# Convolutions, gate and raw steps moved between the gelus of a layered state-space, expert and attention kernel

**Trace summary.** One profiled execution on the slowest core, in us unless ns is written; L12 is line 12 of the kernel. 1 busy time (PEld: TensorE's weight loads), 2 busy tenths in 40 slices (PEclk: granted clock), 3 DMA queues, 4 the chain that ended last, 5 costly groups with the idle time before them and its releaser, 6 DMA issues.

```text
span 1907.5 us, 21246 instructions
## 1 busy us (share of the span) xinstructions
PE 1525.2 (80%) x7346; PEld 978.1 (51%) x7346; DVE 1529.3 (80%) x2216; ACT 1292.8 (68%) x2333; POOL 350.9 (18%) x420
## 2 busy tenths in 40 slices
PE   6365267756787899878987899879987888999998
PEld 2121133533354656555564556545565656677776
DVE  3999999788998889889898989889898999523120
ACT  3535426762687768777878778767878776676866
POOL 0001001210022211222122121212222221222222
PEclk9575578977898999899998999899998999999999
DMA  3257645884388667957787658967778777643334
GB/s 91 58 121 143 140 98 101 171 160 88 75 168 155 114 130 153 178 108 135 142 177 140 121 111 169 177 113 133 141 152 155 137 144 141 124 78 67 67 73 83
DMA packets 86698, 240.06 MB, mean 126 GB/s; under 512 B 7565, under 2 KB 34240, under 8 KB 67520
## 3 DMA queue, kind: packets, MB, share of 16 engines
q0 software_dynamic: 58320, 223.37, 61.6%
q1 hardware_dynamic: 28272, 15.34, 2.8%
HBM read 11.14 MB, written 4.19 MB: 8 GB/s over the span
## 4 chain that ended last, share of the span: by engine, by line
PE 42%; DVE 24%; ACT 19%; issue 10%; DMA 5%; POOL 0%; ACTq 0%; POOLq 0%; DVEq 0%
PE ffn_bank L1338 15%; DVE hs L918 9%; PE ffn_bank L1350 7%; ACT wout_tmp L607 6%; DVE hs L908 5%; PE bc_bank L1350 4%; DVE hs L930 4%; PE prep_bank L1261 3%; ACT dA L571 3%; PE bc_bank L1298 2%; DMA ypost<-hs 2%; ACT L736 2%; PE bc_bank L1338 2%; PE side_bank L1310 1%; PE prep_bank L1278 1%
## 5 line engine op out<-in xcount | busy, mean ns | idle before, releaser
L1338 PE MATMUL ffn_bank<-fnT,w1s 128*128 128x512 f32 x928 | 492.0, 649 | 104.2 <-ACT hid L615 63.8
L918 DVE TENSOR_TENSOR_SCAN hs<-dA,hs 128x1024 f32<-128x1024 f32 x256 | 571.9, 2276 | 0.6 <-ACT dA L571 0.4
L1350 PEld LDWEIGHTS ffn_bank<-w2s,hid 128*128 128x128 f32 x3328 | 408.6, 194 | 32.2 <-issue 23.6
L1350 PE MATMUL ffn_bank<-w2s,hid 128*128 128x128 f32 x3328 | 409.1, 276 | 0.0
L615 ACT ACTIVATE hid<-ffn_bank 128x512 f32<-128x512 f32 x464 | 265.9, 598 | 166.2 <-PE ffn_bank L1338 165.1
L1298 PE MATMUL bc_bank<-bcs,sel 96*128 96x512 bf16 x512 | 218.3, 429 | 192.6 <-DVE hs L908 145.1
L1338 PEld LDWEIGHTS ffn_bank<-fnT,w1s 128*128 128x128 f32 x928 | 183.0, 206 | 314.7 <-issue 143.4
L930 DVE TENSOR_TENSOR hs<-hs,bc_bank 128x1024 f32<-128x1024 f32 x256 | 302.9, 1215 | 43.0 <-PE bc_bank L1298 42.2
L461 POOL DMA_DIRECT2D xres<-wout_tmp x256 | 242.5, 1027 | 453.4 <-ACT wout_tmp L607 418.9
L908 DVE TENSOR_TENSOR hs<-du,bc_bank 128x1024 f32<-128x1024 f32 x256 | 300.1, 1210 | 31.8 <-PE bc_bank L1298 30.8
L450 POOL DMA_DIRECT2D ypost<-hs x128 | 111.9, 874 | 1084.1 <-DVE hs L930 1069.9
(11 more groups left out here) (186 smaller groups left out, 1388.6 us busy)
## 6 DMA issues: line engine op xcount, KB each, us to landing
ypost<-hs POOLq DMA_DIRECT2D x128, 1024.0 KB, 7.1
xres<-wout_tmp POOLq DMA_DIRECT2D x256, 256.0 KB, 7.3
delta<-aux POOLq DMA_DIRECT2D x14, 1024.0 KB, 10.4
delta<-soft POOLq DMA_DIRECT2D x7, 1024.0 KB, 8.2
piX<-in_x SPq DMA_DIRECT2D x8, 512.0 KB, 4.2
xres<-in_x SPq DMA_DIRECT2D x8, 512.0 KB, 10.1
out<-xres SPq DMA_DIRECT2D x8, 512.0 KB, 3.2
w1s<-in_w SPq DMA_DIRECT2D x1, 1024.0 KB, 6.6
```

Of the source, the lines that this page charges most:

```text
L918: last = nc.vector.tensor_tensor_scan(h[:, dh, :], dA[j % 3][:, dh, :], h[:, dh, :], 0.0, ALU.mult, ALU.add)
L1338: nc.tensor.matmul(ffn_bank[bank][:, :], w1s[:, e, fc * P:(fc + 1) * P], fnT[f][:, th * BANK:(th + 1) * BANK], start=True, stop=True).then ...
L1350: last = nc.tensor.matmul(ffn_bank[bank][:, tb * C:(tb + 1) * C], hid[:, v, fc, tb * P:(tb + 1) * P], w2s[:, e, fc, :], start=(fc == 0), s ...
```

**Timings so far.**

| | before |
|---|---|
| time, median of 3 | 1907.17 us |
| the profiled execution's own time, and its span | 1909.2 us, 1907.5 us |
| PE (tensor engine) busy | 1525.2 us, 80% |
| DVE (vector engine) busy | 1529.3 us, 80% |
| ACT (scalar engine) busy | 1292.8 us, 68% |
| POOL (GpSimd) busy | 350.9 us, 18% |
| chain that ended last | PE 42%, DVE 24%, ACT 19%, issue 10%, DMA 5% |
| mean granted clock of the tensor engine, share of full speed | 0.9 |

**Task.**

```python
x = x + mamba(layernorm(x))      # x: 8 sequences of 1024 tokens, 128 channels
x = x + experts(layernorm(x))    # 8 experts, 2 chosen by token, exact gelu, 128 -> 256 -> 128
x = x + attention(layernorm(x))
x = x + experts(layernorm(x))

def mamba(x):                    # it adds its own input, too
    xi, z = split(norm(x) @ in_w.T)            # 256 inner channels each
    xs = silu(conv1d(xi, conv_w) + conv_b)     # 4 taps, causal, by channel
    xp = xs @ xproj_w.T                        # 1 + 16 + 16 columns: raw, B, C
    delta = softplus(xp[..., :1] * dt_w + dt_b)
    h_t = exp(delta * A) * h_(t-1) + delta * B * xs    # 16 states a channel
    y = sum_n(h * C) + xs * D
    return (y * silu(z)) @ out_w.T + x
```

**Modification.** Convolutions: the four products are issued in steps B1 and B2, and each result is kept with its bias (`keep_conv`) behind second products or between the next step's gelus; one silu over all of it follows in B3. Raw comes ahead of B and C in the order of `prep_bank`; its Abs and Relu are read one between each two pairs of gelus in A0 and A1. B and C are made and split in A1 to A3 instead of B3 to A0. The gate z is made, and its silu taken, in step B0 of the sequence's own round instead of A2 of the round before. The scale of y by D (`prep_end`) goes from A3 to between the gelus of the next B0, and the scale of x (`scale_x`) from the end of A3 to between its gelus. The diff, without its blank lines:

```diff
@@ -191,6 +191,7 @@
         xn_ready = sem("xn_ready")
         prep_full = sem("prep_full")
         prep_free = sem("prep_free")
+        conv_ready = sem("conv_ready")
         bc_hi = sem("bc_hi")
         bc_rest = sem("bc_rest")
         bc_mid = sem("bc_mid")
@@ -241,9 +242,9 @@
         P_CONV = TH
-        P_BC = P_CONV + DH * TH
-        P_RAW = P_BC + TH
-        P_Z = P_RAW + TH
+        P_RAW = P_CONV + DH * TH
+        P_BC = P_RAW + TH
+        P_Z = P_BC + TH
         PREP_USES = P_Z + DH * TH
         H_CONV, H_RAW, H_BC, H_Z = (2, 4, 3, 5), (6, 8), (7, 9), 10
@@ -496,12 +497,17 @@
                 nc.scalar.activation(xnT[:, PAD + th * BANK:PAD + (th + 1) * BANK], prep_bank[:, :],
                                      ACT.Identity, scale=gcol[:, 0:1], bias=bcol[:, 0:1]).then_inc(prep_free, 1)
-            def conv_silu(b, q, k):
+            def keep_conv(b, q, k):
                 dh, th = k // TH, k % TH
                 act.wait_ge(prep_full, PREP_USES * (b - 1) + P_CONV + k + 1)
-                nc.scalar.activation(ypost[q][:, dh, th * BANK:(th + 1) * BANK], prep_bank[:, :], ACT.Silu,
+                nc.scalar.activation(ypost[q][:, dh, th * BANK:(th + 1) * BANK], prep_bank[:, :], ACT.Identity,
                                      bias=convb[:, dh:dh + 1]).then_inc(prep_free, 1)
+
+            def conv_silu(b, q):
+
+                act.wait_ge(prep_free, 1 + PREP_USES * (b - 1) + P_RAW)
+                nc.scalar.activation(ypost[q][:, :, :], ypost[q][:, :, :], ACT.Silu).then_inc(conv_ready, 1)
             def z_silu(b, q, k):
                 dh, th = k // TH, k % TH
@@ -524,19 +530,20 @@
                 nc.scalar.activation(bcs[NBC:2 * NBC, q, th * BANK:(th + 1) * BANK], bc_source(b, th)[0:NBC, :],
                                      ACT.Copy).then_inc(bc_mid, 1)
-            def prep_raw(b, q, th):
+            def prep_raw(b, q, th, part):
                 cols = slice(th * BANK, (th + 1) * BANK)
-                act.wait_ge(prep_full, PREP_USES * (b - 1) + P_RAW + th + 1)
-                for dh in range(DH):
-                    nc.scalar.activation(soft[:, dh, cols], prep_bank[:, :], ACT.Abs,
-                                         scale=dtw[:, dh:dh + 1], bias=dtb[:, dh:dh + 1])
-                    last = nc.scalar.activation(delta[q][:, dh, cols], prep_bank[:, :], ACT.Relu,
-                                                scale=dtw[:, dh:dh + 1], bias=dtb[:, dh:dh + 1])
-                last.then_inc(prep_free, 1)
+                dh = part // 2
+                if part == 0:
+                    act.wait_ge(prep_full, PREP_USES * (b - 1) + P_RAW + th + 1)
+                last = nc.scalar.activation((soft if part % 2 == 0 else delta[q])[:, dh, cols], prep_bank[:, :],
+                                            ACT.Abs if part % 2 == 0 else ACT.Relu,
+                                            scale=dtw[:, dh:dh + 1], bias=dtb[:, dh:dh + 1])
+                if part == 2 * DH - 1:
+                    last.then_inc(prep_free, 1)
             def prep_soft(b, q):
-                act.wait_ge(prep_free, 1 + PREP_USES * (b - 1) + P_Z)
+                act.wait_ge(prep_free, 1 + PREP_USES * (b - 1) + P_BC)
                 nc.scalar.activation(soft[:, :, :], soft[:, :, :], ACT.Exp, scale=-1.0).then_inc(m_act, 1)
             def prep_log(b, i):
@@ -551,12 +558,12 @@
                 act.wait_ge(soft_one, b)
                 nc.scalar.activation(aux[:, :, :], aux[:, :, :], ACT.Copy, scale=-1.0).then_inc(rest_signed, 1)
-            def prep_end(b, q):
+            def prep_end(b, q, dh):
                 act.wait_ge(du_ready, b + 1)
-                for dh in range(DH):
-                    last = nc.scalar.activation(ypost[q][:, dh, :], ypost[q][:, dh, :], ACT.Copy, scale=Dcol[:, dh:dh + 1])
-                last.then_inc(yinit, 1)
+                last = nc.scalar.activation(ypost[q][:, dh, :], ypost[q][:, dh, :], ACT.Copy, scale=Dcol[:, dh:dh + 1])
+                if dh == DH - 1:
+                    last.then_inc(yinit, 1)
             def decay(b, q, n):
@@ -583,13 +590,15 @@
                 act.wait_ge(gap_ready, route_use(i, f) + 1)
                 nc.scalar.activation(gap[:, :], gap[:, :], ACT.Exp).then_inc(gap_exp, 1)
-            def scale_x(b, q):
-
-                act.wait_ge(xh_loaded, 16 * (b + 1))
-                for tb in range(TB):
+            def scale_x(b, q, part):
+
+                if part == 0:
+                    act.wait_ge(xh_loaded, 16 * (b + 1))
+                for tb in range(2 * part, 2 * part + 2):
                     last = nc.scalar.activation(xres[b % 3][:, tb, :], xres[b % 3][:, tb, :], ACT.Identity,
                                                 scale=xscale[q][:, 0, tb:tb + 1], bias=xscale[q][:, 1, tb:tb + 1])
-                last.then_inc(x_scaled, 1)
+                if tb == TB - 1:
+                    last.then_inc(x_scaled, 1)
             def weigh_expert(i, f, g, v):
@@ -698,21 +707,28 @@
             for th in range(TH):
                 prep_high(0, 0, th)
                 prep_mid(0, 0, th)
-            prep_end(0, 0)
+            for dh in range(DH):
+                prep_end(0, 0, dh)
             decay(0, 0, 0)
             decay(0, 0, 1)
             def among(q, i, slot, mslot, pair):
                 h, m, p = has(i, 1), has(i, 2), has(i, -1)
+                if slot == "B0" and i > 0 and has(i, 0) and pair < DH:
+                    prep_end(i, q, pair)
+                if slot == ("A3" if p else "A2") and has(i, 0):
+                    scale_x(i, q, pair)
                 if slot == "B1" and p and pair < TH:
                     prep_turned(i + 1, pair)
+                if slot in ("B2", "B3") and p and pair == 0:
+                    keep_conv(i + 1, 1 - q, 1 if slot == "B2" else 3)
                 if slot == "B2" and h and pair % 2 == 0:
                     norm_turned(i, LN_FFN1, pair // 2)
-                if slot == "A0" and p and pair == 0:
-                    prep_mid(i + 1, 1 - q, 0)
-                if slot == "A0" and p and pair == 3:
-                    prep_high(i + 1, 1 - q, 1)
+                if slot in ("A0", "A1") and p:
+                    prep_raw(i + 1, 1 - q, 0 if slot == "A0" else 1, pair)
+                if slot in ("A2", "A3") and p and pair == 0:
+                    prep_mid(i + 1, 1 - q, 0 if slot == "A2" else 1)
                 if mslot == "A0" and m and pair % 2 == 0:
                     norm_turned(i, LN_ATT, pair // 2)
                 if mslot == "A0" and m and pair % 2 == 1:
@@ -740,22 +756,21 @@
                             gelu(i, f, g, 2 * pair + 1)
                         among(q, i, slot, mslot, pair)
-                    silus = {"B2": (1, 2), "B3": (3,), "A2": (0, 1, 2, 3)}.get(slot, ()) if p else ()
-                    silu = z_silu if slot == "A2" else conv_silu
-                    early = (len(silus) + 1) // 2
+                    if slot == "B3" and p:
+                        silu_set()
+                        conv_silu(i + 1, 1 - q)
+                    silus = (0, 1, 2, 3) if slot == "B0" and has(i, 0) and i > 0 else ()
+                    early = 2
                     if silus:
                         silu_set()
-                        if slot == "A2" and h:
-
-                            act.wait_ge(gated, rows(i, 1) * TH + TH)
                         for k in silus[:early]:
-                            silu(i + 1, 1 - q, k)
+                            z_silu(i, q, k)
                         if mslot == "A2" and m:
                             norm_turned(i, LN_FFN2, 0)
                     if silus and experts:
                         weigh_expert(i, f, g, 0)
                     for k in silus[early:]:
-                        silu(i + 1, 1 - q, k)
+                        z_silu(i, q, k)
                     if silus and mslot == "A2" and m:
                         norm_turned(i, LN_FFN2, 1)
                     if exps:
@@ -770,10 +785,7 @@
                         norm_rsqrt(i, LN_ATT)
                     if not silus and experts:
                         weigh_expert(i, f, g, 0)
-                    if slot == "A0" and p:
-                        prep_mid(i + 1, 1 - q, 1)
                     if slot == "A1" and p:
-                        prep_raw(i + 1, 1 - q, 1)
                         prep_soft(i + 1, 1 - q)
                     for n in (2 * s + 2, 2 * s + 3):
@@ -787,32 +799,26 @@
                             if experts:
                                 weigh_expert(i, f, g, 1)
                                 weigh_expert(i, f, g, 2)
+                            if slot in ("B1", "B2") and p:
+                                keep_conv(i + 1, 1 - q, 0 if slot == "B1" else 2)
                             if not silus and mslot == "A2" and m:
                                 norm_turned(i, LN_FFN2, 1)
+                            if slot in ("A1", "A2") and p:
```

(52 more changed lines are left out.)

**Estimate beforehand.** No engine is full; a ring of waits among three engines bounds the round. About 12 + 7 + 2.6 - 2 = 20 us, a third taken, some 6 us in seven rounds, about 40 us: 1869 us, range 1832 to 1899.

**Effect.** Run time went down by 1.6%.

The kernel takes 1878.42 us, the median of four runs (1873.33 to 1881.42); the kernel before took 1907.11 us beside it (four runs, 1906.52 to 1909.52). The ratio is 0.9837, with a 95% interval of 0.9821 to 0.9853: 28.7 us less. Predicted were 1869 us, with a range of 1832 to 1899 us.

What follows compares the result with a forecast made beforehand.

Steps and rivals of the forecast that it cites:

- its sum: Scalar engine, per round: about 12 + 7 + 2.6 - 2 = 20 us at best.
- no engine is full: Middle round of 212 us: vector engine busy 189.7, tensor engine 183.3, scalar engine 160.2 us.
- scalar work behind the last gelu of a step is on the path: Scalar work between a step's last gelu and its weighings delays the round; 12.3 us of work was to move to gaps.
- work between gelus is nearly free: Between gelus the scalar engine already waits 27.8 us a round for first products, 3.5 us in each of eight steps.
- Most of 9.1 us of waits a round: Scalar engine's waits for convolutions, which are read late: most were to go, entered as about 7 us a round.
- The risk that the vector engine would wait for the later copies of B and C: B and C, split one to two steps later, make the vector engine wait; part of the slower case, chance 0.11.
- What the sixth step loses, the first gains: Gate's products, silus and one load move to the step where the vector engine also gates y; no net gain or loss.
- its strongest way to the other side: First step: gate's products delay projection and residual, B and C come late; 2 us net a round, 1921 us; slower 0.11.
- a third of the sum: Of the scalar engine's 20 us a round, some 6 us were taken as gain, in seven rounds about 40 us.
- the scalar side: Scalar engine's savings per round: moved work, convolution waits and table loads, less one larger silu; about 20 us at best.
- the small idle time of the vector engine: Vector engine idles 22.3 us of a 212 us round, partly inside its own short chains, so the round cannot shrink by 20.
- a ring of three: Expert products wait for gelus and weighings, the scalar engine for products, vector-engine state updates for rows queued behind expert products.

**Why the prediction was right, and where its sum was not.**

**The measured outcome.** The change made the kernel 28.7 us faster, 1907.1 to 1878.4 us. The main cause is that scalar work was taken from behind the last gelu of a step to between gelus, so that the tensor engine waits less for the scalar engine: 18.3 us for gelus and weighings in a middle round before, 6.3 us after. Its two largest waits for the vector engine grew meanwhile, from 8.3 to 15.7 us together. The parts of the change need one another. Three parts that make it up, each tried alone on the kernel before, gave 1.6 us (scales of x and y), 11.4 us (convolutions) and 1.6 us (raw, B, C and gate), 14.6 us together, and the two of 1.6 are within the noise. The change without its scales took 1913.2 us, 4.7 us more than the kernel before beside it. So the scales are worth nothing alone and some 34 us in the whole.

**How the parts meet.** The steps of a round are B0 to B3 and A0 to A3. Summed over the rounds of one profiled execution of each kernel, the change took 19.4 us more off than its three parts together: 9.8 more off B0, 12.1 off B2, and 2.5 less off the rest. In B0 the trace shows how. Moved between gelus, the scales bring the scalar engine to B0 some 4 us sooner against the vector engine. On the kernel before, that time is spent waiting: 3.9 us for a second expert product, and then 6.7 us for the first product of B1, which stands behind the second projection and so behind the vector engine's residual (6.4 us without the move). In the changed kernel B0 also has the gate's products and silus. Without the scales moved, the tensor engine waited 2.9 us for a gelu at the start of B0, the gate came late, and the vector engine waited 4.7 us for the reciprocal root that stands behind the gate's silus; B0 took 37.4 us. With them it waited 3.0 us and B0 took 34.1 us. Over all rounds B0 holds 17.5 of the 28.0 us that the profiled execution without the scales was longer. In B2 each part alone made the step longer (6.1, 3.9 and 4.5 us over the rounds) and the change only by 2.4; the tensor engine is busy through all of B2 of a middle round after the change, 25.4 of 25.4 us, so a cost that each part pays alone seems to be paid once. That was not tested.

**Right: which work was on the path.** The prediction said that no engine is full, that scalar work behind the last gelu of a step is on the path, and that work between gelus is nearly free. The chain that ended last had the scalar engine on 19% before and on 3% after, while its busy time went from 1292.8 to 1284.7 us. The waits for first expert products, into which the work was moved, fell from 27.8 to 17.0 us a round. But the share of the chain is no measure of the gain: without its scales the changed kernel has the scalar engine on 6% of it, and gained nothing. The Trainium skill, "ScalarE: Activation LUTs", section "Table sets: the hidden batching unit", says that cheap functions such as relu, abs, copy and identity are in every set; by that rule they can stand between gelus at no load. The trace agrees: a middle round has 18 table loads where it had 20, with Abs, Relu, Copy and Identity between gelus.

**Right: the convolutions.** Most of 9.1 us of waits a round was to go, and all of it went. But the convolutions alone gave 11.4 us: in the measured round B3 and the A steps shrank by 6.1 us, while B1 and B2, where the products now stand, grew by 2.8. Waits for second products took the place, 20.3 us a round in the changed kernel instead of 6.4. The risk that the vector engine would wait for the later copies of B and C did not come: it waited 2.4 us for them in the middle round before and none after.

**Wrong: the gate was taken as neutral.** "What the sixth step loses, the first gains" failed. (The step that loses is A2, the seventh.) With the gate alone moved the kernel took 1916.8 us, 8 us more: B0 grew by 7.9 us in the measured round, A2 and A3 gave back 4.5. Its fourth product stands behind the first projection and the root of the next norm behind its silus. With the root taken ahead of them the changed kernel took 1867.3 us, 12.5 us more off against the kernel before beside it. The prediction named the gate's delay of the projection as its strongest way to the other side, which was the right risk; 16.0 us of B0, over the rounds, hung on the order of two things on the scalar engine.

**Mis-sized: a third of the sum, in seven rounds.** About 20 us a round were put on the scalar side and 6 us taken of it, in seven rounds, about 40 us in all; it came to 28.7 us. (The window that the scales of x were read from has nine of them, 3.7 us, and a round has eight, 3.2 us; and 40 us off 1907.2 is 1867, not 1869.) In the profiled executions rounds 1 to 6 gained 2.4 to 7.4 us each, 5.1 on average, so the size was near. The seventh lost 1.2 us: it prepares no sequence, so it has neither the convolutions nor the raw steps, and should not have been counted. The first round was said to keep its time and so were the last three, and they did: from its first scan to that of the next round the first gained 0.9 us, and the last three lost 0.8; 4.0 us more were gained ahead of the first scan, where both kernels have the same work. That the size was near owes something to luck. The third was not worked out from a wait, and the reason given, the small idle time of the vector engine, was not shown to be the limit: a cap would make the parts add up to more than the whole, they add up to half of it, and one more move still gave 12.5 us. What it stood for is a sum of items of both signs: scales that bought nothing alone and carry 34 us in company, and a gate that cost 8 us alone.

**What to carry to other kernels.**

Time taken off one engine of a ring of three is worth only what the next step can use. Look at the step that follows, for what its first waits end on, before the moved work is put into the sum. When several moves are made together, take each out of the whole as well as trying it alone, since the one that is worth nothing alone (1.6 us) can be the one without which the rest gives nothing (34 us). Where a chain of small operations gates another engine, such as a root for a norm, try it ahead of bulk work that waits for a third engine, even at one more table load: 1.3 us of load took 3.4 us off the step here. Judge such a move by the whole execution, for in the one round that was measured closely other steps gave back all but 0.9 us of it, and the kernel still gained 12.5.

**What the runs showed of the hardware.**

The cost of a short idle time of the tensor engine went on after it. After 6.49 us without work the second projection took 3.75 us in the changed kernel, where the first, after steady work, took 1.95 us. The changed kernel, tensor engine in B0, and its busy times over the slow projection:

```profile
1026.29 1.95 PE L1315 MATMUL side_bank<-outw,ypost 128*128 128x128 f32 x16
...
1037.59 3.75 PE L1315 MATMUL side_bank<-outw,ypost 128*128 128x128 f32 x16 [6.49 <-DVE xres L954]
...
1037.60:1041.20 3.60, 3.60 (x17) 3.54 (x18) 0.00 (x0) 2.07 (x5) 0.00 (x0) 0.50 0.00 0
```

The granted clock was 0.50 in that stretch, the lower of the two levels, 1.2 GHz. So the wait for the residual cost the tensor engine 6.5 us and then another 1.8. The kernel before has the same at a wait of 4.3 us: its second projection took 3.6 us, its first 1.95. The Trainium skill, "TensorE: Matmul & The Clock Gate", section "Part 1: The HAM clock gate (the "warmup" mystery)", has the same two levels, with the lower one after idle time; the trace agrees.
